# First normalisation by statistics instructions and ScalarE, run-ins added by one-hot products on TensorE, two slabs more scattered in the counting stage

**Profile.** How to read it: one execution, slowest core, us unless ns; L and a number is a source line. 1 busy time by engine, 2 the same in 40 slices (tenths; PEclk the granted TensorE clock), 3 DMA queues, 4 the chain that set the end, 5 groups by cost and what they waited for, 6 DMA issues and landing times. The chain is left out here.

```text
span 5900.6 us, 31232 instructions
## 1 busy us (share of the span) xinstructions
PE 2146.7 (36%) x9792; PEld 1092.5 (19%) x9792; DVE 1892.8 (32%) x3515; ACT 362.2 (6%) x562; POOL 3078.5 (52%) x3203
## 2 busy tenths in 40 slices
PE   0113542302233546789999999800000000000000
PEld 0112530101111222344444444400000000000000
DVE  9999972100000001122111122532222322322322
ACT  0110001100000000012111122100000000000000
POOL 0005777777777777700000000077777777777775
PEclk9655556656666778999999999955555555555555
DMA  9401000101111323446777766533333333333332
GB/s 413 189 0 29 0 0 22 44 0 48 51 55 58 106 90 116 146 97 211 246 227 237 231 222 219 201 101 104 102 108 103 102 109 102 102 109 102 102 109 83
DMA packets 512074, 693.06 MB, mean 117 GB/s; under 512 B 107493, under 2 KB 450790, under 8 KB 498774
## 3 DMA queue, kind: packets, MB, share of 16 engines
q1 hardware_dynamic: 409974, 584.87, 28.9%
q0 software_dynamic: 101984, 106.70, 6.9%
HBM read 472.55 MB, written 218.80 MB: 117 GB/s over the span
## 5 line engine op out<-in xcount | busy, mean ns | idle before, releaser
L1588 POOL DMA_INDIRECT gathered<-scratch_table,late_parts x1568 | 1490.2, 950 | 1798.9 <-ACTq L1549 1321.4
L121 POOL DMA_INDIRECT scratch_counts<-cells x1568 | 1529.7, 976 | 490.5 <-issue 477.7
L1631 DVE SCALAR_TENSOR_TENSOR best<-best,cap_slots,gathered 128x128 f32<-128x128 f32 x1568 | 555.0, 354 | 1352.4 <-DMA gathered<-scratch_table,late_parts 1300.2
L1667 PE MATMUL banks<-identity,all_through_spread 128*128 128x128 f32 x1 | 0.4, 448 | 1964.0 <-DVE all_through_spread L1642 1964.0
L1437 DVE SCALAR_TENSOR_TENSOR difference<-banks,packed,gate_r 128x512 f32<-128x512 f32 (+1 forms) x65 | 46.8, 720 | 1746.5 <-ACT gate_z L1293 1746.4
L1163 PE MATMUL banks<-counts_window,m_parts 128*128 128x512 f16 (+1 forms) x1274 | 289.3, 393 | 770.8 <-DMA counts_window<-scratch_counts 770.8
L1056 PE MATMUL banks<-counts_window,m_parts 128*128 128x512 f16 (+1 forms) x2548 | 536.1, 369 | 4.0 <-DMA counts_window<-scratch_counts 3.1
L1667 PEld LDWEIGHTS banks<-identity,all_through_spread 128*128 128x128 f32 x1 | 0.2, 183 | 1964.2 <-issue 1964.2
L1163 PE MATMUL banks<-counts_window,late_parts 128*128 128x512 f16 (+1 forms) x1274 | 289.5, 388 | 82.3 <-DMA counts_window<-scratch_counts 63.0
L1163 PEld LDWEIGHTS banks<-counts_window,m_parts 128*128 128x128 f16 x1274 | 126.2, 103 | 934.3 <-issue 792.5
L1056 PEld LDWEIGHTS banks<-counts_window,m_parts 128*128 128x128 f16 x2548 | 243.4, 99 | 293.9 <-issue 34.2
(11 more groups left out here) (247 smaller groups left out, 2200.1 us busy)
## 6 DMA issues: line engine op xcount, KB each, us to landing
counts_window<-scratch_counts SPq DMA_DIRECT2D x48, 3200.0 KB, 11.6
counts_window<-scratch_counts SPq DMA_DIRECT2D x48, 3072.0 KB, 11.3
scratch_maxima<-best SPq DMA_DIRECT2D x98, 1024.0 KB, 4.1
scratch_counts<-zeros SPq DMA_DIRECT2D x13, 6272.0 KB, 51.3
counts_window<-scratch_counts SPq DMA_DIRECT2D x55, 512.0 KB, 6.0
scratch_counts<-cells POOLq DMA_INDIRECT x1568
scratch_table<-counts_window SPq DMA_DIRECT2D x49, 512.0 KB, 2.6
gathered<-scratch_table,late_parts POOLq DMA_INDIRECT x1568, 2.5
```

What stands on the lines that cost most here:

```text
L121: nc.gpsimd.indirect_dma_start(out=dram["counts"], out_offset=bass.IndirectOffsetOnAxis(ap=indices[:, s, j:j + 1], axis=0), in_=counts[:, ...
L1588: nc.gpsimd.indirect_dma_start(out=rows[:, slot, j, :], out_offset=None, in_=dram["table"], in_offset=bass.IndirectOffsetOnAxis(ap=mem["ta ...
L1631: v.scalar_tensor_tensor(out=best[:, slot, j, :], in0=before, scalar=cap_slots[:, slot, j:j + 1], in1=rows[:, slot, j, :], op0=ALU.min, op ...
```

**Old kernel.**

| what | before |
|---|---|
| median of three executions | 5902.78 us |
| profiled execution, its own time | 5902.37 us |
| its span in the trace | 5900.6 us |
| GpSimd busy | 3078.5 us (52%) |
| VectorE busy | 1892.8 us (32%) |
| TensorE busy | 2146.7 us (36%) |
| scatters: 1568, mean | 976 ns, about 1.26 us from start to start |
| last scatter of the counting stage / first of the next | 939.92 / 953.69 us |
| TensorE's idle time ahead of 953.09 us, the next stage's first product | 108.3 us |
| statistics and aggregation instructions of the second normalisation, 49 each | 10.8 and 4.7 us busy |

**Computes.**

```python
h = jnp.maximum(_layernorm(x, axis=-1), 0.0)
x = x + _L0_gnn_ref(h, edge_index, ...)      # encoder, 5 steps: m = h @ w; agg = segment_sum(m[src], dst); GRU; decoder
h = jnp.maximum(_layernorm(x, axis=-1), 0.0)
x = x + _L1_gnn_ref(h, weight, bias, src, dst, edge_type_8)

def _L1_gnn_ref(h, weight, bias, src, dst, rel):
    hw = jnp.einsum('ni,rio->rno', h, weight)
    msg = hw[rel, src] + bias[rel]
    agg = jax.ops.segment_max(msg, dst, num_segments=n)
    agg = jnp.where((in_deg > 0)[:, None], agg, 0.0)      # in_deg: edges per node
    return jax.nn.relu(hw[-1] + agg + bias[-1])
```

**Patch.** The first normalisation takes mean and variance from 49 statistics and 49 aggregation instructions of VectorE, and ScalarE applies scale and shift in 49 activations; before, VectorE ran two reductions and three passes with two inputs over all rows. `SHARE` goes from 22 to 24. In the last layer the run-ins are no longer repaired in DRAM: a row of places (stored by the counting stage, loaded to all partitions) is compared with each partition's run-in end, which gives a one-hot matrix; 49 products with a column of ones say which nodes have no run-in, and 49 products with the maxima brought in put those beside the node's gathered row, where VectorE takes the larger. The last slab is gathered, raised and written in quarters, and `finish` becomes part of `running_maximum`.

```diff
-SHARE = 22
+SHARE = 24
-def norm_first(nc, dve, given, x, n):
-    done(v.memset(n["eps"][:], 1e-5))
-    done(v.tensor_reduce(n["mean"][:], given, AX, ALU.add))
-    done(v.tensor_scalar(n["mean"][:], n["mean"][:], 1.0 / FEAT, None, ALU.mult))
-    done(v.tensor_tensor(x, given, n["mean"][:].unsqueeze(2).broadcast_to([P, TILES, FEAT]), ALU.subtract))
-    done(v.tensor_tensor(n["squares"], x, x, ALU.mult))
-    done(v.tensor_reduce(n["var"][:], n["squares"], AX, ALU.add))
-def norm_middle(nc, act, n):
-    nc.scalar.activation(n["std"][:], n["var"][:], ACT.Sqrt, bias=n["eps"][:, 0:1],
-                         scale=1.0 / FEAT).then_inc(n["rooted"], 1)
-def norm_last(nc, dve, x, n, normed):
-    v.reciprocal(n["scale"][:], n["std"][:]).then_inc(*step.add())
-    v.tensor_tensor(x, x, n["scale"][:].unsqueeze(2).broadcast_to([P, TILES, FEAT]),
-                    ALU.mult).then_inc(normed, 1)
+def norm_statistics(nc, dve, given, n):
+    for k in range(TILES):
+        v.bn_stats(n["stats"][:, k, :], given[:, k, :]).then_inc(n["stats_done"], 1)
+    for k in range(TILES):
+        dve.wait_ge(n["stats_done"], k + 1)
+        v.bn_aggr(n["moments"][:, k, :], n["stats"][:, k, :]).then_inc(n["moments_done"], 1)
+    dve.wait_ge(n["rooted"], 1)
+    done(v.reciprocal(n["scale"], n["std"]))
+    done(v.tensor_tensor(n["shift"], n["moments"][:, :, 0], n["scale"], ALU.mult))
+    done(v.tensor_scalar(n["shift"], n["shift"], -1.0, None, ALU.mult))
+def norm_apply(nc, act, given, x, n, normed):
+    act.wait_ge(n["moments_done"], TILES)
+    nc.scalar.activation(n["std"], n["moments"][:, :, 1], ACT.Sqrt, bias=n["eps"]).then_inc(n["rooted"], 1)
+    act.wait_ge(n["step"].sem, NORM_STEPS)
+    for k in range(TILES):
+        nc.scalar.activation(x[:, k, :], given[:, k, :], ACT.Identity, bias=n["shift"][:, k:k + 1],
+                             scale=n["scale"][:, k:k + 1]).then_inc(normed, 1)
...
 def running_maximum(nc, mem, dram):
...
-            for slot in range(2):
-                pool.wait_ge(written[slot], 16 * (SLABS // 2))
-            pool.wait_ge(consts, CONSTS)
-            where = bass.IndirectOffsetOnAxis(ap=mem["run_in_end"][:, 0:1], axis=0)
-            nc.gpsimd.indirect_dma_start(out=fixed[:], out_offset=None, in_=dram["maxima"], in_offset=where,
-                                         bounds_check=NO_EDGE_ROW, oob_is_err=False).then_inc(fix_read, 16)
-            pool.wait_ge(join_step, JOINED)
-            nc.gpsimd.indirect_dma_start(out=dram["maxima"], out_offset=where, in_=fixed[:], in_offset=None,
-                                         bounds_check=NO_EDGE_ROW, oob_is_err=False).then_inc(fix_written, 16)
-            pool.wait_ge(fix_written, 16)
+            pool.wait_ge(zero_out, 16)
+            pool.wait_ge(written[0], 16 * (SLABS // 2))
+            pool.wait_ge(written[1], 16 * (SLABS // 2 - 1))
+            pool.wait_ge(last_written, 64)
+            for k in range(TILES):
+                nc.gpsimd.indirect_dma_start(
+                    out=result[:, k, :], out_offset=None, in_=dram["maxima"],
+                    in_offset=bass.IndirectOffsetOnAxis(ap=mem["node_place"][:, k:k + 1], axis=0)).then_inc(fetched[k // BATCH], 16)
...
             for slot in range(2):
                 maxima(0, slot, False)
-            with dve.Fori(1, SLABS // 2) as pair:
+            dve.wait_ge(places_in, 16)
+            v.tensor_scalar(ends_here[:], ends_here[:], mem["run_in_end"][:, 0:1], None, ALU.is_equal).then_inc(hot, 1)
+            dve.wait_ge(counted, 1)
+            v.tensor_scalar(no_run_in[:], psum[:, 0, 0:TILES], -1.0, 3.0e38, ALU.add, ALU.mult).then_inc(counted_read, 1)
+            with dve.Fori(1, SLABS // 2 - 1) as pair:
                 for slot in range(2):
                     maxima(pair, slot, True)
...
+            maxima(SLABS // 2 - 1, 0, True)
+            maxima(SLABS // 2 - 1, 1, True, final=True)
...
-            v.tensor_tensor(fixed[:], fixed[:], psum[:, 2, 0:FEAT], ALU.max).then_inc(join_step, 1)
+            v.tensor_copy(brought[:], psum[:, 2, 0:FEAT]).then_inc(join_step, 1)
+            for b in range(BATCHES):
+                tiles = slice(b * BATCH, (b + 1) * BATCH)
+                dve.wait_ge(fetched[b], 16 * BATCH)
+                for k in range(b * BATCH, (b + 1) * BATCH):
+                    dve.wait_ge(spread_done, k // 4 + 1)
+                    ins = v.scalar_tensor_tensor(out=result[:, k, :], in0=psum[:, 3 + k // 4 % SPREAD_BANKS, k % 4 * P:(k % 4 + 1) * P],
+                                                 scalar=no_run_in[:, k:k + 1], in1=result[:, k, :], op0=ALU.add, op1=ALU.max)
+                    ins.then_inc(taken, 1)
...
+            pe.wait_ge(hot, 1)
+            for k in range(TILES):
+                mm_ = mm(psum[:, 0, k:k + 1], ends_here[:, k * P:(k + 1) * P], ones[:], start=True, stop=True)
...
+                for i, k in enumerate(tiles):
+                    mm_ = mm(psum[:, 3 + g % SPREAD_BANKS, i * P:(i + 1) * P], ends_here[:, k * P:(k + 1) * P], brought[:],
+                             start=True, stop=True)
...
+            sp.wait_ge(self_done, len(groups()))
+            sp.dma_start(ends_here[:], places.broadcast_to([P, ROWS])).then_inc(places_in, 16)
...
+            put(SLABS // 2 - 1, 0)
+            for q in range(4):
+                sp.wait_ge(step, LAST_SLAB * SLAB + (q + 1) * QUARTER)
+                sp.dma_start(maxima[:, LAST_SLAB, q * QUARTER * FEAT:(q + 1) * QUARTER * FEAT],
+                             best[:, 1, q * QUARTER:(q + 1) * QUARTER, :].rearrange("p c f -> p (c f)")).then_inc(last_written, 16)
```

More of the change, by code:

```diff
@@ L67 @@
 PACKED = _at
-NORM_STEPS = 6
+NORM_STEPS = 3
 KEY_STEPS = 18
@@ L499, in groups, with norm_buffers @@
     return [list(range(g, min(g + 4, TILES))) for g in range(0, TILES, 4)]
-def norm_buffers(nc, ctx, name, squares):
-    def sb(what, shape):
-        return ctx.enter_context(nc.sbuf_tensor(f"{name}_{what}", shape, F32))
+def norm_buffers(nc, ctx, name, at):
     def sem(what):
         return ctx.enter_context(nc.semaphore(f"{name}_{what}"))
-    return {"squares": squares, "mean": sb("mean", [P, TILES]),
-            "var": sb("var", [P, TILES]), "std": sb("std", [P, TILES]), "scale": sb("scale", [P, TILES]),
-            "eps": sb("eps", [P, 1]), "step": Count(sem("norm_step")), "rooted": sem("rooted")}
-def norm_first(nc, dve, given, x, n):
+    return {"stats": at[:, :6 * TILES].rearrange("p (k c) -> p k c", c=6),
+            "moments": at[:, 6 * TILES:8 * TILES].rearrange("p (k c) -> p k c", c=2),
+            "std": at[:, 8 * TILES:9 * TILES], "scale": at[:, 9 * TILES:10 * TILES], "shift": at[:, 10 * TILES:11 * TILES],
+            "eps": at[:, 11 * TILES:11 * TILES + 1],
+            "eps_set": sem("eps_set"), "stats_done": sem("stats_done"), "moments_done": sem("moments_done"),
+            "rooted": sem("rooted"), "step": Count(sem("norm_step"))}
+def norm_statistics(nc, dve, given, n):
     v, step = nc.vector, n["step"]
-    AX = mybir.AxisListType.X
     def done(ins):
@@ L522, in done @@
         dve.wait_ge(step.sem, step.value)
[L524 to L529 removed]
+    v.memset(n["eps"], 1e-5).then_inc(n["eps_set"], 1)
+    for k in range(TILES):
[7 more added lines that the diff above has]
+    done(v.tensor_scalar(n["shift"], n["shift"], -1.0, None, ALU.mult))
     assert step.value == NORM_STEPS
[L533 removed]
+def norm_apply(nc, act, given, x, n, normed):
+    act.wait_ge(n["eps_set"], 1)
+    act.wait_ge(n["moments_done"], TILES)
+    nc.scalar.activation(n["std"], n["moments"][:, :, 1], ACT.Sqrt, bias=n["eps"]).then_inc(n["rooted"], 1)
     act.wait_ge(n["step"].sem, NORM_STEPS)
[L536 to L547 removed]
+    for k in range(TILES):
+        nc.scalar.activation(x[:, k, :], given[:, k, :], ACT.Identity, bias=n["shift"][:, k:k + 1],
+                             scale=n["scale"][:, k:k + 1]).then_inc(normed, 1)
 def describe_edges(nc, mem, dram):
@@ L616, in _ @@
             sp.dma_start(dram["cap"], cap[:]).then_inc(kept, 16)
-            sp.wait_ge(kept, 32)
+            sp.wait_ge(node_step.sem, PLACE_STEP)
+            sp.dma_start(dram["places"], place_f[:]).then_inc(kept, 16)
+            sp.wait_ge(kept, 48)
         @block.vector
@@ L787, in propagate @@
         x = both[:, :TILES * FEAT].rearrange("p (k f) -> p k f", f=FEAT)
-        squares = both[:, TILES * FEAT:].rearrange("p (k f) -> p k f", f=FEAT)
         parts = [sb("m_parts", [P, TILES, 2, FEAT], F16), mem["late_parts"]]
@@ L794, in propagate @@
         gate_bias = sb("gate_bias", [P, 2], F32)
-        norm = norm_buffers(nc, ctx, "encoder", squares)
+        norm = norm_buffers(nc, ctx, "encoder", both[:, TILES * FEAT:])
         ones_mat = sums_b[:, :P]
@@ L1010, in _ @@
                 mm(psum[:, 4 + t % 4, :3 * FEAT], w("conv", t), w.wide("wih", 0, 3 * FEAT), start=True, stop=True).then_inc(joined, 1)
-            pe.wait_ge(normed, 1)
             for g, tiles in enumerate(groups()):
@@ L1014, in _ @@
```

(148 more changed lines are left out.)

**Estimate beforehand.** The prediction took GpSimd's chain of scatters and the tail behind the last gather to set the end. Its terms, -17 - 22 + 2.5 + 4 = about -33 us, gave 5870 us, range 5857 to 5886.

**After the run.** The edit saved 0.64% of the run time.

| what | before | after |
|---|---|---|
| median of four executions | 5903.45 us (5896.24 to 5906.45) | 5864.5 us (5861.64 to 5867.9) |
| profiled execution, its own time | 5902.37 us | 5866.88 us |
| its span in the trace | 5900.6 us | 5865.2 us |
| last scatter starts | 2509.32 us | 2487.65 us |
| first gather starts | 3831.63 us | 3807.40 us |

The ratio of the times is 0.9936, with a 95% interval of 0.9919 to 0.9953: 39 us were gained. The two traces differ by 35.4 us, and the table cuts that into stretches: -24.2 us up to the first gather, +7.4 over the gathers, -23.05 from the last gather to the first final one, +2.5 over the 49 final gathers, +2.0 behind them.

The account below looks back on a forecast made before the run.

Parts of the forecast that it names:

- the tail: Between the last gather and the first final gather: quarters and no repair let the final gathers start 22 us earlier.
- the hold: First normalisation: two-input VectorE passes stop GpSimd's scatters, statistics instructions would not; the scatter chain gains about 17 us.
- the waits: TensorE's 833.7 us of waiting for count windows: the encoder starting 40 us later vanishes in it.
- the way to a slower kernel: Early windows' waits do not absorb the later encoder: 40 - 7 us added against 20 gained, about 5916 us; slower: 0.03.
- Two more slabs in the counting stage therefore change nothing by themselves.: Counting stage, 24 slabs instead of 22: scatters only move ahead of the encoder, no gain by itself.
- a change of stage: Before the first final gather: one of the items between the last maxima and that gather, given no size of its own.
- The comparison of places with run-in ends: VectorE's comparison over 128x6272 may hold GpSimd up for some 4 us.
- Seven operations behind the last gather: Seven more VectorE operations of 0.35 us each stand behind the last gather: +2.5 us.

**Why the prediction was right, and where a step of it failed.**

The prediction was 5870 us, 33 us of gain; the measured median is 5864.5, 39 us of gain. The range and the direction held, but one step was wrong.

**Main cause.** The gain comes from GpSimd, the engine that issues the indirect DMAs on which both the windows of counts and the tail wait. About 17 us are scatters (the indirect DMAs that write the matrix of counts) that three two-input passes of VectorE no longer hold up: with the old normalisation put back alone the kernel took 5882.06 us, 17.6 more. About 7 us are a shorter DRAIN, the instruction with which GpSimd ends the counting stage and for which all other engines wait: with 22 slabs put back alone the kernel took 5872.23 us, 7.7 more. 23 us are the tail between the last gather and the first final gather, 29.08 us before and 6.03 after: the last slab is written in quarters, and the repair of the run-ins in DRAM and the end of the stage are gone. Against these stand 2.7 us of one gather held by the comparison of places, 2.5 us more for the final gathers and 2.0 us behind them: -17.6 - 7.7 - 23.05 + 2.7 + 2.5 + 2.0 = -41, where -39 was measured. The sum mixes medians and trace, and it leaves out 4.7 us by which the other gathers were slower in the trace, evenly spread and of a cause that stays open.

**Right: the hold.** The prediction read from the three long scatters that passes with two inputs stop GpSimd while reductions do not, and that statistics instructions would not either. After the change no scatter beside the first normalisation is longer than 0.96 us. With the three passes put back as scalar_tensor_tensor instructions the same three scatters took 6.39 to 6.52 us and the kernel 5884.13 us, so it is not the name of the operation. It is not the full-size output either, as TENSOR_TENSOR passes that write 128x2048 elements from one input in SBUF and one in PSUM left the scatters beside them at 0.96 us. What is left is the two inputs in SBUF, though no run varied these alone. The Trainium skill, page "SBUF — State Buffer", section "Who interferes with whom", says that a VectorE instruction with two SBUF inputs contends with a GpSimd instruction that reads SBUF, and that reductions never contend on this chip. By these rules the trace agrees, 6.30 to 6.52 us against 0.96. The same section tells of a probe in which tensor_tensor did not stall a DMA. The indirect DMAs here, each with a list of indices in SBUF, were stalled, and the measurement decides for them.

**Right: the waits.** The encoder was to start 40 us later and vanish in TensorE's waits for count windows. It started 35 us later (987.9 instead of 953.1 us), and the waits took it up, 833.7 us before and 770.5 after. So the way to a slower kernel that the prediction named, early windows that do not absorb the later encoder, did not come about.

**Wrong: "Two more slabs in the counting stage therefore change nothing by themselves."** The step counted scatters and took the pause at the stage's end, 12.8 us, for a constant. It is mostly a DRAIN of GpSimd whose length goes by the number of indirect DMAs in the stage: 10.51 us after 352 of them, 3.97 after 384, 6.59 after 416, 9.20 after 448. That 24 slabs lie near the low end of that sawtooth is luck, as the step saw no gain in the number at all; with 22, 24, 26 and 28 the kernel took 5872.2, 5864.5, 5868.0 and 5870.1 us. This missing term of 6.5 us (7.7 by the medians) is about what the forecast fell short by.

**Sizes.** The tail was put at 22 us and is 23. Of it the quarters are 5.4 us by the medians and 7 in the trace (with the last slab in one piece the kernel took 5869.92 us), and 9.35 are the DRAIN at the end of a stage that no longer ends there; the prediction had only "a change of stage" for that. The comparison of places with run-in ends was to hold GpSimd for 4 us and held it for 2.7. Seven operations behind the last gather were put at 2.5 us and took 1.90. Missed altogether: the 49 final gathers took 66.9 us instead of 64.3, because two of the three closing passes in each of the first six batches of seven gathers now fall on a gather (1.3 to 1.5 us each), where before it was mostly one.

**What to carry to other kernels.**

An engine that only issues DMAs can be the one that sets the end: look for those of its instructions that are far longer than their median, and see what another engine ran beside them. When GpSimd has DMAs to issue, replace long VectorE passes with two SBUF inputs by ScalarE or by forms beside which these traces show no hold: statistics instructions, reductions, or a pass with one of its inputs in PSUM. One input alone is no guarantee, as the comparison below shows. A pause at a stage's end is work of some engine: read what it does there before it is taken for a constant, and where GpSimd drains, choose the number of its DMAs in the stage, or do without the stage's end.

**What the runs showed of the hardware that was not expected.**

- GpSimd's DRAIN behind indirect DMAs of 128 rows follows a sawtooth in their number: the values after 352, 384, 416, 448, 1120, 1152, 1184 and 1216 scatters, and after 1570 gathers and repairs, lie within 0.03 us of 2.66 + 1.31 x ((n - 32) mod 112) / 16. What it does in that time no run shows. The formula does not hold for every stage: it gives 4.05 us for 49 indirect DMAs and for 1617. The last DRAIN of the kernel, entered while the final gathers still run, ended 4.05 us behind the last of them in the kernel before (49 in that stage), but 6.7 us behind it in the changed kernel (1617 in the stage). There the output is still being stored, so it costs nothing.
- A pass of one input, the comparison over 128x6272 that took 3.49 us, held a gather for 3.61 us, while one-input reductions of the same size, 6.69 us long, held none: nearly twice the speed, and the hold with it. The Trainium skill, page "SBUF — State Buffer", section "Who interferes with whom", says that tensor_scalar can enter a faster mode that takes the port pair shared with GpSimd. The 3.61 us agree with that.
- In the traces a scatter or gather differs by 2 to 4 ns from kernel to kernel, 4 to 6 us per stage: 1493.3 us for the gathers in the two traces with the old normalisation and this tail, 1496.3 to 1497.3 us in the five with the new one. The two executions traced with the old normalisation were also 11 and 10 us shorter than their medians, those with the new one at most 2.4 us off; so between the traces the old normalisation costs only 4 and 7 us. The medians, 17.6 and 19.6 us, fit the 16.4 us of the three held scatters. Why those two executions were shorter stays open.
